# Causal attention: the diagonal's mask as a selection on GpSimd instead of a product on TensorE

### What does this kernel compute?

```python
q, k = split(x @ W_attn + b_attn)              # B, 16 heads, T, 8
scores = q @ k.T / sqrt(8)
scores = where(key > query, -inf, scores)       # causal
w = softmax(scores)                             # over the keys
y = sum over heads of (w @ x) * head_weights[head]
x = norm(x + y)
```

### Which lines change?

The mask product and its constant go. GpSimd sets the keys above the diagonal to zero in the exponentials, in place, after ScalarE has written them, and counts this with a semaphore `capped`; a group of products (`weigh`) waits for as many squares as it reads.

```diff
-                    at = kb * P - half * BANK
-                    lo = max(at, 0)
+                    lo = max(kb * P - half * BANK, 0)
...
                     mm = nc.tensor.matmul(bank[:, lo:BANK],
                                           heads.k_stack[s][0:STACK, j, kb * P:(kb + 1) * P],
                                           heads.q_stack[s][0:STACK, j, half * BANK + lo:(half + 1) * BANK],
-                                          start=True, stop=at < 0)
-                    if at >= 0:
-                        mm = nc.tensor.matmul(bank[:, at:at + P], core.ident_bf[:, :],
-                                              core.causal_mask[:, :], start=False, stop=True)
+                                          start=True, stop=True)
                     mm.then_inc(*heads.scored.up())
                 elif kind == "weigh":
                     b, h, half, head, nq, t = args
                     o = (QB * h + nq) // 2
                     if new(exped, t):
                         pe.wait_ge(*exped.at(t))
+                    pe.wait_ge(*capped.at(QB * h + nq + 1))
...
+                elif kind == "exp" and args[3] >= args[1] * QB:
+                    u, half, j, kb, t, h = args
+                    at = kb * P - half * BANK
+                    diagonal = exps[h % 2][:, kb, at:at + P]
+                    pool.wait_ge(*exped.at(t + 1))
+                    nc.gpsimd.affine_select(diagonal, diagonal, pattern=[[1, P]], compare_op=ALU.is_ge,
+                                            fill=0.0, base=0, channel_multiplier=-1).then_inc(*capped.up())
```

More of the change, by code:

```diff
@@ L828, in _ @@
             for name, dst in (("ones", core.ones), ("flip", core.flip),
-                              ("causal_strip", core.causal_strip), ("causal_mask", core.causal_mask)):
+                              ("causal_strip", core.causal_strip)):
                 nc.sync.dma_start(dst[:, :], const[name][:, :]).then_inc(*const_loaded.up(16))
@@ L846, in _ @@
             sp.wait_ge(*stored.at(64))
-            sp.wait_ge(*const_loaded.at(64))
+            sp.wait_ge(*const_loaded.at(48))
         @block.tensor
@@ L864, in _ @@
             pe.wait_ge(*stepped.at(1))
-            pe.wait_ge(*const_loaded.at(64))
+            pe.wait_ge(*const_loaded.at(48))
             tern.total_on_pe(pe, ring[:, 0, :])
@@ L913, in _ @@
             nc.scalar.copy(core.ident_bf[:, :], core.ident[:, :]).then_inc(*cast.up())
-            a.wait_ge(*const_loaded.at(64))
+            a.wait_ge(*const_loaded.at(48))
             nc.scalar.copy(core.flip_bf[:, :], core.flip[:, :]).then_inc(*cast.up())
@@ L2352, in causal_attention @@
     part = [st.sbuf(f"part{i}", [P, 2, C]) for i in range(3)]
-    x_made, y_zeroed, exped, weighted = (st.sem(n) for n in ("x_made", "y_zeroed", "exped", "weighted"))
+    x_made, y_zeroed, exped, capped, weighted = (
+        st.sem(n) for n in ("x_made", "y_zeroed", "exped", "capped", "weighted"))
     inverted, scaled, summed, x_added = (st.sem(n) for n in ("inverted", "scaled", "summed", "x_added"))
@@ L3843, in constants @@
     c["causal_strip"] = strip
-    c["causal_mask"] = np.where(i[:, None] > i[None, :], f(-1e30), f(0)).astype(bf16)
     return c
@@ L3868, in build @@
         core.causal_strip = sbuf("causal_strip", [P, BANK])
-        core.causal_mask = sbuf("causal_mask", [P, P], BF16)
         core.q_parts = dram("q_parts", (n_batch, SPLITS, C, T), BF16)
```

### What does the profiler show before the change?

The page is one execution under the profiler, slowest core; times in us unless marked ns, Lnnn a source line. Parts: engine busy times, 40 slices in busy tenths (PEclk is TensorE's granted clock), DMA queues, the critical chain, the costliest instruction groups (busy, mean ns, idle before and its releaser), DMA issues. The chain is left out here.

```text
span 5955.1 us, 87145 instructions
## 1 busy us (share of the span) xinstructions
PE 5515.6 (93%) x32386; PEld 2785.2 (47%) x32386; DVE 4035.8 (68%) x7079; ACT 2747.2 (46%) x4392; POOL 1089.8 (18%) x731
## 2 busy tenths in 40 slices
PE   6999997789999999999999899979999999997999
PEld 2333333445477777742222377633333433434676
DVE  7888885775677777779989422367777777773412
ACT  4656665222233333357777534334444344442333
POOL 0110100220022232310120000023433333341000
PEclk7999998788999999999999899989999999998999
DMA  4211210001211111111111100000000000001000
GB/s 87 45 31 29 40 20 11 0 0 33 41 29 27 27 32 21 36 21 32 36 36 25 30 1 1 1 23 14 13 12 12 12 12 12 12 15 36 4 4 8
DMA packets 119335, 131.32 MB, mean 22 GB/s; under 512 B 44772, under 2 KB 68116, under 8 KB 118596
## 3 DMA queue, kind: packets, MB, share of 16 engines
q1 hardware_dynamic: 118408, 125.07, 10.1%
q10 hardware_dynamic: 504, 0.69, 0.1%
HBM read 102.29 MB, written 22.07 MB: 21 GB/s over the span
## 5 line engine op out<-in xcount | busy, mean ns | idle before, releaser
L3540 DVE TENSOR_REDUCE wide_max_parts<-wide_p 128x2 f32<-128x1024 f32 x512 | 613.8, 1219 | 133.2 <-PE wide_p L3444 120.8
L732 ACT ACTIVATE attn_w<-l_p 128x512 f32<-128x512 f32 x1024 | 549.3, 597 | 276.1 <-DVE l_p L1176 152.0
L2488 PE MATMUL caus_p<-caus_x_one,big 128*128 128x129 f32 x4608 | 639.8, 286 | 0.0
L583 DVE TENSOR_REDUCE l_max_parts<-l_p 128x2 f32<-128x1024 f32 x512 | 601.8, 1218 | 47.5 <-PE l_p L559 43.1
L2572 ACT ACTIVATE big<-caus_p 128x512 f32<-128x512 f32 (+3 forms) x768 | 345.5, 489 | 573.2 <-PE caus_p L2474 417.7
L583 DVE TENSOR_REDUCE rot_max_parts<-rot_p 128x2 f32<-128x1024 f32 x488 | 574.0, 1218 | 49.8 <-PE rot_p L559 47.5
L2488 PEld LDWEIGHTS caus_p<-caus_x_one,big 128*128 128x128 f32 x4608 | 590.2, 198 | 35.6 <-issue 2.2
L2932 ACT ACTIVATE moe_hidden<-moe_experts,moe_b 128x512 f32<-128x512 f32 x512 | 351.0, 687 | 527.0 <-PE moe_experts L2920 526.9
L3463 PE MATMUL wide_p<-wide_q,wide_k 64*128 64x512 f32 x2048 | 529.2, 595 | 0.0
L3643 ACT ACTIVATE attn_w<-wide_p 128x1024 f32<-128x1024 f32 x342 | 350.1, 1024 | 354.6 <-PE wide_p L3463 351.0
L2942 PEld LDWEIGHTS moe_experts<-big,moe_hidden 128*128 128x128 f32 x4096 | 474.2, 192 | 50.4 <-issue 49.3
(11 more groups left out here) (552 smaller groups left out, 8250.7 us busy)
## 6 DMA issues: line engine op xcount, KB each, us to landing
pair_q_stack<-q_parts SPq DMA_DIRECT2D x576, 32.0 KB
pair_k_stack<-k_parts SPq DMA_DIRECT2D x576, 32.0 KB
wide_inverse<-inverse_rows SPq DMA_DIRECT2D x64, 256.0 KB
l_q_stack<-q_parts SPq DMA_DIRECT2D x279, 32.0 KB
l_k_stack<-k_parts SPq DMA_DIRECT2D x279, 32.0 KB
big<-in_L_ffn_W SPq DMA_DIRECT2D x32, 256.0 KB, 5.9
q_parts<-pair_parts_q SPq DMA_DIRECT2D x8, 768.0 KB, 3.6
k_parts<-pair_parts_k SPq DMA_DIRECT2D x8, 768.0 KB, 3.6
```

Of the source, the lines that this page charges most:

```text
L583: self.nc.vector.tensor_reduce(self.max_parts[:, 2 * p:2 * p + 2, n, half], pair[:, :, 0:self.width(n, half)], AX.X, ALU.max).then_inc(*se ...
L732: self.nc.scalar.activation(self.exps[t % len(self.exps)], bank, ACT.Exp).then_inc(*self.exped.up())
L2488: mm = nc.tensor.matmul(outs[o % 2][:, nq % 2 * (C + 1):(nq % 2 + 1) * (C + 1)], exps[h % 2][:, kb, nq * P:(nq + 1) * P], x_one[b % 2][:, ...
L3540: nc.vector.tensor_reduce(max_parts[:, :, n, h], side, AX.X, ALU.max).then_inc(*maxed.up())
```

### How fast was the old version?

| | |
|---|---|
| time, median of 3 runs | 5949.95 us (5943.79 to 5955.69) |
| profiled execution, own time | 5956.9 us |
| its span in the trace | 5955.1 us, 87145 instructions |
| PE busy | 5515.6 us (93%) |
| DVE busy | 4035.8 us (68%) |
| ACT busy | 2747.2 us (46%) |
| POOL busy | 1089.8 us (18%) |
| mask products, start of first and last | 1626.0 to 2571.1 us, 512 of them |
| granted TensorE clock, mean | 0.949 |

### What was predicted before the run?

TensorE was taken to bound the causal stage most of the time, VectorE leading in short stretches. From 5950 us, 24 saved on mask products and 8 given back by GpSimd's bursts made 5934 us, between 5906 and 5964.

### What happened to the run time?

The kernel needs nearly the same time, 0.21% less.

The changed kernel took 5938.66 us (median of 16 runs, 5932.58 to 5948.17) against 5953.12 us before (16 runs, 5943.79 to 5959.27): 14.5 us less, ratio 0.9979, 95% interval 0.9972 to 0.9986. It is faster by little, and by about as much as was forecast (5934 against 5950).

A forecast was written before the change was run, and what follows sets the result against it.

The forecast's parts named there:

- TensorE bounds the stage: Causal stage: TensorE is the limit most of the time, busy 192.16 us of a 200 us piece, against VectorE's 146.19.
- A mask product costs 0.06 us: Causal stage, TensorE: 512 mask products go, say 32 us with the halved clock; less a quarter where VectorE leads, 24 us saved.
- The selections are hidden but for bursts of GpSimd's other work: GpSimd: 512 selections of about 0.25 us, hidden in steady work; eight bursts where a split runs give back 8 us.
- More than a thousand further waits on TensorE: TensorE: over a thousand added waits should be met already and cost nearly nothing.
- The clock: TensorE, causal stage: a halved clock only raises the mask products' price, from 31 us to say 32.

### Why was the prediction right, and what made up its sum?

The forecast was 5934 us, 16 us less; measured were 14.5 us less. The main cause of the gain is the 512 small products that TensorE no longer does: at an equal clock the stage lost 31.5 us. The main cause of its being no larger is TensorE's clock, which stood longer at its lower level and took 16.6 us back. The forecast had less than the first and nothing of the second. The direction, the size and the range held, but that the sum came so close is luck: two errors cancelled.

- **TensorE bounds the stage, and a product taken off it shortens it.** Right. Compared product by product at the full clock, the stage lost 31.5 us.
- **A mask product costs 0.06 us, 31 us in all, of which a quarter is lost to VectorE: 24 us.** Both too small a cost and too large a deduction. Behind a score product 128 wide a mask cost 58 ns, but behind one 512 wide 110 ns (443 to 333 ns from the score product to the second weighted product behind it, medians). The f32 weights of the weighted products come after it, and behind a short product the second of them starts 163 ns after the first instead of some 113. The forecast had read only the distance to the next product. With it, the 449 masks at the full clock cost about 78 ns each: 24.1 us of direct distances and 10.9 us of the ones behind them, 35.0 us. Of these 31.5 us came out, so about a tenth was lost to waits and not a quarter. This term of the sum was mis-sized.
- **The selections are hidden but for bursts of GpSimd's other work, three casts and two subtractions of 7.4 us in all, which cost 8 us.** That they are mostly hidden is right. A selection took 294 ns; TensorE waited for one 10 times, 4.7 us in all. But the steps of a split do not stand in one burst: they are spread over some 20 us, at most a subtraction and a cast at once (3.2 us), and the seven waits behind them sum to 1.7 us. The other three, 3.0 us, stand behind the addition of y to x at a sequence's end, which the forecast did not name. With the selections and their waits left out the kernel took 5933.5 us, 5 us less than with them, a difference within the overlap of the two intervals.
- **More than a thousand further waits on TensorE cost nearly nothing.** Right in the cost: with both the mask products and the selections in place the kernel took 5945.9 us, not more than the 5951.9 us of the kernel before. The number was wrong: the change adds 512 waits to TensorE, one to each group of weighted products, and 512 to GpSimd.
- **The clock.** The forecast allowed for the clock only in the price of a mask; it had nothing for a change of the clock itself. This is the step that failed, and the main cause of the shortfall. The time at 1.2 GHz in the stage rose from 99.2 to 144.4 us, 27.3 of these 45.2 us at TensorE's short waits for VectorE's maxima, once in nearly every unit of four heads, and 16.6 us of the 31.5 us gained were lost where the clock differed. That these waits bring the falls is shown: with 416 useless products put into them the falls there vanished, the stage stood at full clock for 215 us on end, and the kernel took 5908.6 us, 30 us less than the changed kernel. That the missing products and not the selections lengthened the falls is shown by two more kernels: with neither masks nor selections the falls at these waits summed to 102.4 us, as in the changed kernel; with both to 51.2 us, and in the kernel before to 75.1 us, and the mean clocks of all their runs, in the table below, go the same way. How the missing products lengthen them is not shown. The further pauses behind the one of 1.21 us grew from 0.41 to 0.56 us, and the falls came later behind it: 1.4 to 2.2 us for 12 of 13, where before 7 of 13 came within 0.8 us and lasted 3.4 us instead of 6.8. Putting back only 64 products in the head where the pauses are gave 5930.6 us in the median, but the one of its five executions with a trace had the long and late falls all the same, although its further pauses were 0.30 to 0.41 and 0.26 us. That speaks for the timing rather than the pauses' length, and does not decide it.

All kernels fall into one account. The mean clock is over the whole program; the row of before has 20 runs, that of the changed kernel its own 16. The mean time of a kernel's runs multiplied with the mean granted clock of the same runs is an estimate of what it would take at the full clock throughout (it counts the waits, too, as if they went with the clock):

| kernel | median us | mean clock | time x clock |
|---|---|---|---|
| before | 5951.9 | 0.9505 | 5657.9 |
| changed | 5938.7 | 0.9478 | 5629.1 |
| no masks, no selections | 5933.5 | 0.9477 | 5624.9 |
| masks and selections | 5945.9 | 0.9519 | 5660.2 |
| changed, 64 products back | 5930.6 | 0.9488 | 5628.8 |
| changed, waits filled | 5908.6 | 0.9552 | 5644.2 |

By this estimate the change is worth 29 us and the selections cost 4; by the clock column 0.0027 x 5939 us / 0.95, about 17 us, were given back. The useless products cost 15 us at the full clock, and the better clock returned three times that.

The Trainium skill, "TensorE: Matmul & The Clock Gate", section "HAM oscillation — how this bites in real kernels", puts the penalty of a slowed stretch at its length times one less the ratio of the clocks, here a half. Half of the 45.2 us by which the slow time grew is an estimate of 23 us; the distances measured gave 16.6 + 1.5 = 18 us, somewhat less; at the changes of sequence the slow time grew by 10.2 us and the distances by 0.2. The Trainium skill, "TensorE: Matmul & The Clock Gate", section "A second HAM failure mode: psum-queue depth-cycling", tells of a kernel in which TensorE idled so briefly and often between groups of products that its clock swung. The trace agrees: in the changed kernel no pause ahead of the falls was longer than 1.21 us, apart from the changes from one sequence to the next and the last unit of the stage.

### What carries over to other kernels?

Before pricing an instruction taken off TensorE, look at the granted clock behind each of TensorE's short waits: what is removed around such a wait can lengthen the stretch at the lower clock behind it, and here that cost half of what it saved. Read a product's cost over the distances of the next two products, not of the next alone. Where a stage has one short recurring wait with a fall of the clock behind it, filling or splitting that wait is worth trying; here it gave 30 us, twice what the change itself did.

### What did the runs show of the hardware?

- A pause of TensorE of 1.21 us, with some of 0.2 to 0.6 us around it, was followed by a fall of the granted clock to 1.2 GHz in nearly every unit, 0.1 to 2.5 us behind it before and 1.4 to 2.2 us behind it for 12 of 13 after; with the pauses filled by 18 and 8 products of 128 columns there was none.
- Before, the 7 falls that began at most 0.8 us behind this pause lasted 3.4 us, the 6 later ones 6.8 us.
- A kernel with the same products on TensorE and 512 selections on GpSimd more (masks and selections both) was no slower than the one with the masks alone: 5945.9 against 5951.9 us.
- A selection of 128x128 f32 elements in place on GpSimd took 294 ns, and the 128x256 addition beside it stayed at 726 ns (725 before); VectorE's 128x1024 maxima stayed at 1219 ns (1220 before).
- Behind a bf16 product 128 columns wide the second record of an f32 product starts 163 ns after the first, behind wider ones some 113 ns.
